# C rows by DMA in the state loop, and SwiGLU by pairs of batches, in a two-layer kernel

### What is the reference?

```python
def _L0_attn_ref(x, W_in, conv_w, conv_b, W_x, W_dt, b_dt, A_log, D, W_out):
    ...
    u = jax.nn.silu(xc.transpose(0, 2, 1))
    dbc = u @ W_x
    delta_r = dbc[..., :dt_rank]
    Bm = dbc[..., dt_rank:dt_rank + d_state]
    Cm = dbc[..., dt_rank + d_state:]
    delta = jax.nn.softplus(delta_r @ W_dt + b_dt)
    A = -jnp.exp(A_log)
    deltaA = jnp.exp(delta[..., None] * A)
    dBu = delta[..., None] * Bm[:, :, None, :] * u[..., None]

    def step(h, inp):
        dA_t, dBu_t, C_t = inp
        h = dA_t * h + dBu_t
        y_t = jnp.einsum('bdn,bn->bd', h, C_t)
        return (h, y_t)
    ...
    y = ys.transpose(1, 0, 2) + u * D
    y = y * jax.nn.silu(res)
    return y @ W_out

def _L0_ffn_ref(x, w_gate, w_up, w_down):
    ...
    def _act_quant(x):
        scale = 127.0 / jnp.clip(jnp.max(jnp.abs(x), axis=-1, keepdims=True), 1e-05)
        xq = jnp.clip(jnp.round(x * scale), -128.0, 127.0) / scale
        return x + jax.lax.stop_gradient(xq - x)

    def _bitlinear(x, w):
        return jnp.einsum('bsi,oi->bso', _act_quant(x), _weight_quant(w))
    gate = jax.nn.silu(_bitlinear(x, w_gate))
    up = _bitlinear(x, w_up)
    return _bitlinear(gate * up, w_down)
```

### Which lines change?

- TensorE drives nine states (4, 5, 7, 8, 9, 11, 12, 13, 15) in place of six; the scaled dt*u has two buffers and is made two states ahead; dt*u is turned ahead of the loop.
- The 16 rows of C are copied once to DRAM and read back, each to all partitions, to places in memory that are free by then; the one-hot matmuls and ScalarE's copies of C go.
- The table of exp and ln is loaded ahead of the copies of `skip`, the second one behind the first pair's turned products.
- SwiGLU goes by pairs of batches: VectorE rounds for batches 0 and 1, GpSimd for 2 and 3; the scales, the products of the second pair, its norms, queries and gate columns move behind the first pair's, into the first batch of the gated attention.
- The idle matmuls (`keep_warm`) are placed anew.

```diff
-BY_PE = tuple(range(5, NS, 2))
+BY_PE = (4, 5, 7, 8, 9, 11, 12, 13, 15)
+BY_B = tuple(n for n in range(NS) if n not in BY_PE)
+C_GROUPS = [(0, 1), (1, 2), (2, 5), (5, 8), (8, 12), (12, NS)]
-FILLS = {"early_in": 24, "ctx_in": 3, "queries": 5, "bc_parts": 16, "hidden": 12, "hidden_rest": 12, "swiglu_out": 4}
+FILLS = {"early_in": 24, "ctx_in": 3, "queries": 5, "bc_parts": 16, "loop": 12, "swiglu_in": 32, "gates": 7, "gates_rest": 4, "gated_in": 13}
...
-        du_B = turn("ssm", [NB, DH, P])
+        du_B = turn("ssm", [2, NB, DH, P])
+        c_region = turn("ssm", [3, T])
         b_tok = sb("b_tok", [P, NB, NS])
+        c_own = sb("c_own", [P, 2, T])
+        c_dram = nc.dram_tensor("c_scratch", (NS, T), F32)
...
-            return 1 if n == 1 else 0
+            return BY_B.index(n) % 2 * 2
+
+        def c_rows(n):
+
+            if n < 2:
+                return c_own[:, n, :]
+            if n < 5:
+                return c_region[:, n - 2, :]
+            if n < 8:
+                return (xn_T[:, :], k_T[:, :], xb[:, :, :].rearrange("p b d -> p (b d)"))[n - 5]
+            if n < 12:
+                return diff[:, n - 8].rearrange("p h k -> p (h k)")
+            return X[n - 9].rearrange("p b d -> p (b d)")
...
+            sp_.wait_ge(S["bc_f32"], 1)
+            sp_.dma_start(c_dram.ap(), bc_f32[NS:BC, :]).then_inc(S["c_out"], 16)
+            sp_.wait_ge(S["c_out"], 16)
+            for n in range(NS):
+                sp_.dma_start(c_rows(n), bass.AP(c_dram, n * T, [[0, P], [1, T]])).then_inc(c_in[c_group(n)], 16)
...
-                pool.wait_ge(S["c_sb"], n + 1)
+                pool.wait_ge(c_in[c_group(n)], c_full(n))
-                done(pool.tensor_tensor(read[:, k % 3, :], state[:, k % 3, :], c_sb[:, n % 2, :], ALU.mult), "read")
+                done(pool.tensor_tensor(read[:, k % 3, :], state[:, k % 3, :], c_rows(n), ALU.mult), "read")
             for i in (3, 4):
                 quantise_weight(i)
+            for b in (2, 3):
+                pool.wait_ge(S["xn"], 2 * NB + 2)
+                pool.wait_ge(S["ln_rstd"], 2 * NB + b + 1)
+                done(pool.tensor_scalar(xn[:, b, :], X[2][:, b, :], mv[:, b, 0:1], rstd[:, b:b + 1],
+                                        ALU.subtract, ALU.mult), "xn")
+            for b in (2, 3):
+                pool.wait_ge(S["q_mul"], 2)
+                link(pool.tensor_scalar(q_rnd[:, b, :], xn[:, b, :], q_mul[:, b:b + 1], ROUND, ALU.mult, ALU.add))
+                done(pool.tensor_scalar(xq[:, b, :], q_rnd[:, b, :], -ROUND, None, ALU.add), "xq")
+            for b in (2, 3):
+                pool.wait_ge(S["h_mul"], 2)
+                link(pool.tensor_scalar(h_rnd[:, b, :], hid[:, b, :], h_mul[:, b:b + 1], ROUND, ALU.mult, ALU.add))
+                done(pool.tensor_scalar(hq[:, b, :], h_rnd[:, b, :], -ROUND, None, ALU.add), "hq")
...
+            act.preload_act_table_set("natural_log_exp_and_others")
             for hf in range(DH):
                 done(act.activation(skip[:, hf, :], ident, ACT.Copy, scale=C("d_skip", hf)), "skip")
             act.wait_ge(S["dbc_ps"], 1)
             done(act.activation(dt_low[96:96 + DTR, :], bank[6][96:96 + DTR, :], ACT.Copy), "dt_sb")
+            act.wait_ge(S["bc_f32"], 1)
             done(act.activation(bc_parts[:, :], bank[6][0:3 * BC, :], ACT.Copy), "bc_hi")
-            act.preload_act_table_set("natural_log_exp_and_others")
-
...
-            def copy_c(n):
-                act.wait_ge(S["c_ps"], n + 1)
-                if n >= 2:
-                    act.wait_ge(S["read"], DH * (n - 1))
-                done(act.activation(c_sb[:, n % 2, :], bank[2][:, :], ACT.Copy), "c_sb")
...
                 i = BY_PE.index(n)
-                if i:
-                    act.wait_ge(S["drive_pe"], DH * i)
-                else:
+                if i >= 2:
+                    act.wait_ge(S["drive_pe"], DH * (i - 1))
+                elif i == 0:
                     act.wait_ge(S["b_tok"], 1)
                     act.wait_ge(S["duT_sb"], DH)
                 for b in range(NB):
-                    ins = act.activation(du_B[:, b].rearrange("p h c -> p (h c)"), du_T[:, b].rearrange("p h c -> p (h c)"),
+                    ins = act.activation(du_B[:, i % 2, b].rearrange("p h c -> p (h c)"), du_T[:, b].rearrange("p h c -> p (h c)"),
                                          ACT.Copy, scale=b_tok[:, b, n:n + 1])
                 done(ins, "du_B")
...
-                if hf == 0 and n:
-                    copy_c(n)
...
+                                        ACT.Copy), "b_tok")
+                if k in (2, 4):
+                    copy_du_T(k // 2 - 1)
+                if hf == DH - 1 and n + 2 in BY_PE:
+                    scale_du(n + 2)
             for b in range(NB):
                 rsqrt_var(2, b)
             act.preload_act_table_set("silu_and_others")
-            act.preload_act_table_set("natural_log_exp_and_others")
-            round_hidden(0)
-            round_hidden(1)
             copy_hq_T(0)
             copy_hq_T(1)
-            round_hidden(2)
-            round_hidden(3)
-            copy_hq_T(2)
-            copy_hq_T(3)
+            act.preload_act_table_set("natural_log_exp_and_others")
...
             rsqrt_var(3, 0)
             rsqrt_var(3, 1)
             copy_xn_T(2, 0)
-            rsqrt_var(3, 2)
             copy_g(0)
-            rsqrt_var(3, 3)
             copy_xn_T(2, 1)
-            copy_xn_T(2, 2)
-            copy_xn_T(2, 3)
             copy_g(1)
-            copy_g(2)
-            copy_g(3)
+            copy_hq_T(2)
...
+                    if b == 0 and g == 1:
+                        rsqrt_var(3, 2)
+                    if b == 0 and g == 2:
+                        copy_hq_T(3)
+                if b == 0:
+                    rsqrt_var(3, 3)
+                    for late in (2, 3):
+                        copy_xn_T(2, late)
+                        copy_g(late)
...
+            dve.wait_ge(S["dbc_ps"], 1)
+            done(dve.tensor_copy(bc_f32[:, :], bank[6][0:BC, :]), "bc_f32")
...
-                moments(2, b)
+                if b:
+                    averaged(b - 1)
+                stats_at = spread_of(2, b)
+            normed(2, 0)
+            averaged(NB - 1)
+            normed(2, 1)
...
+            def rounded(src, mul, rnd, dst, b, ready):
+                link(dve.tensor_scalar(rnd[:, b, :], src[:, b, :], mul[:, b:b + 1], ROUND, ALU.mult, ALU.add))
+                done(dve.tensor_scalar(dst[:, b, :], rnd[:, b, :], -ROUND, None, ALU.add), ready)
+
             dve.wait_ge(S["xn"], 2 * NB + 2)
-            token_steps(xn, q_abs, q_step, q_inv, q_mul, 0, "q_mul",
-                        [lambda: normed(2, 2), lambda: normed(2, 3)])
+            token_steps(xn, q_abs, q_step, q_inv, q_mul, 0, "q_mul")
+            dve.wait_ge(S["q_mul"], 1)
+            for b in (0, 1):
+                rounded(xn, q_mul, q_rnd, xq, b, "xq")
...
             hidden(0)
             hidden(1)
             dve.wait_ge(S["hid"], 2)
-            token_steps(hid, h_abs, h_step, h_inv, h_mul, 0, "h_mul", [lambda: hidden(2)])
+            token_steps(hid, h_abs, h_step, h_inv, h_mul, 0, "h_mul")
+            dve.wait_ge(S["h_mul"], 1)
+            for b in (0, 1):
+                rounded(hid, h_mul, h_rnd, hq, b, "hq")
+            out_scale(0)
+            swiglu_out(0)
+            stats_at = spread_of(3, 0)
+            swiglu_out(1)
+            averaged(0)
+            stats_at = spread_of(3, 1)
+            averaged(1)
+            hidden(2)
+            normed(3, 0)
+            normed(3, 1)
             hidden(3)
...
+            dve.wait_ge(S["hid"], NB)
+            token_steps(hid, h_abs, h_step, h_inv, h_mul, 1, "h_mul", [lambda: maximum(0, 0)])
+            out_scale(1)
+            maximum(0, 1)
+            maximum(0, 2)
+            maximum(0, 3)
+            gate_columns(0)
             shifts(0)
+            swiglu_out(2)
+            moments(3, 2)
...
+                    if b == 0 and g == 1:
+                        swiglu_out(3)
+                        moments(3, 3)
+                    if b == 0 and g == 2:
+                        normed(3, 3)
                     if b + 1 < NB:
                         maximum(b + 1, g)
+                    if b == 0 and g == 0:
+                        normed(3, 2)
+                    if b == 1 and g == 0:
+                        gate_columns(1)
...
+                    ins = pe.transpose(bank[1][:, b * BC:b * BC + BC], bc_f32[:, b * P:b * P + P], ident[0:BC, 0:BC])
+            pe.wait_ge(S["b_tok"], 1)
+            keep_warm(FILLS["loop"], 1)
+            turn_du(0)
             for k in range(NS * DH):
                 n, hf = k // DH, k % DH
-                if k in (2, 4):
-                    turn_du(k // 2 - 1)
-                if hf == 0 and n + 2 < NS and n != 1:
+                if k == 1:
+                    turn_du(1)
+                if hf == 0 and n + 2 in BY_B:
```

(170 more changed lines are left out.)

71 lines of the change are left out of this document (18 added, 53 removed).

### Where does the old version spend its time?

One profiled execution on the slowest core, in us unless ns is written; L12 is line 12 of the kernel. 1 busy time (PEld: TensorE's weight loads), 2 busy tenths in 40 slices (PEclk: granted clock), 3 DMA queues, 4 the chain that ended last, 5 costly groups with the idle time before them and its releaser, 6 DMA issues.

```text
span 252.2 us, 5066 instructions
## 1 busy us (share of the span) xinstructions
PE 204.2 (81%) x1873; PEld 142.4 (56%) x1875; DVE 176.1 (70%) x486; ACT 126.0 (50%) x299; POOL 80.7 (32%) x91
## 2 busy tenths in 40 slices
PE   8998986998899688988927777999999798894213
PEld 5676775887663243434413454688787687772002
DVE  2559476553199999999787665767965777645775
ACT  3432334426695789898267853342343234445421
POOL 7021300002737788878920010000002653541000
PEclk9999999798897999999975789999999799998555
DMA  6999920000003888100000006000000000000001
GB/s 201 421 429 408 417 95 3 1 3 0 3 0 41 93 92 93 15 3 0 1 0 0 0 6 164 0 3 0 0 3 0 0 4 4 0 5 1 0 0 42
DMA packets 6745, 16.07 MB, mean 64 GB/s; under 512 B 321, under 2 KB 5057, under 8 KB 5697
## 3 DMA queue, kind: packets, MB, share of 16 engines
q1 hardware_dynamic: 6432, 15.62, 21.5%
q10 hardware_dynamic: 288, 0.13, 0.2%
HBM read 13.39 MB, written 2.35 MB: 62 GB/s over the span
## 4 chain that ended last, share of the span: by engine, by line
PE 43%; DVE 18%; ACT 14%; POOL 10%; issue 9%; DMA 3%; another core or an unknown queue 2%; SPq 0%; DVEq 0%; POOLq 0%; ACTq 0%
PE bank L1175 36%; POOL region L429 6%; DVE region L976 3%; PE bank L1269 3%; PE bank L1579 3%; DMA ctx_T_sb<-ctx_T 3%; POOL diff L439 2%; ACT region L616 2%; ACT region L584 1%; DVE neg_max L815 1%; DVE diff L823 1%; DVE bank L957 1%; DVE ext L1136 1%; ACT region L499 1%
## 5 line engine op out<-in xcount | busy, mean ns | idle before, releaser
L429 POOL TENSOR_TENSOR region<-region 128x512 f32<-128x512 f32 x31 | 39.1, 1272 | 8.5 <-DVE region L976 7.7
L976 DVE TENSOR_TENSOR_SCAN region<-region,bank 128x512 f32<-128x512 f32 x32 | 37.8, 1208 | 1.5 <-PE bank L1431 1.4
L1175 PE MATMUL bank<-region,early_sb 128*128 128x512 f32 x64 | 31.9, 601 | 0.4
L499 ACT ACTIVATE region<-bank 128x512 f32<-128x512 f32 x32 | 18.7, 594 | 24.1 <-PE bank L1269 24.1
L395 POOL TENSOR_TENSOR xb<-x,rows_sb 128x512 f32<-128x512 f32 x3 | 3.8, 1262 | 71.3 <-DVE x L1074 41.3
L1175 PE MATMUL bank<-ctx_T_sb,region 128*32 128x128 f32 (+1 forms) x288 | 25.1, 311 | 0.7 <-ACT region L673 0.4
L455 ACT ACTIVATE lnv<-mv,eps_col 128x1 f32<-128x1 f32 x24 | 7.0, 291 | 30.0 <-DVE mv L758 28.8
L1269 PE MATMUL bank<-early_sb,diff 128*128 128x128 f32 x128 | 19.9, 287 | 2.2 <-POOL diff L439 1.9
L616 ACT ACTIVATE region<-region,a_neg 128x508 f32<-128x508 f32 x32 | 21.3, 708 | 0.3 <-POOL region L418 0.3
L439 POOL TENSOR_TENSOR diff<-region,neg_max 128x512 f32<-128x512 f32 x16 | 16.5, 1044 | 13.6 <-DVE neg_max L834 8.6
L1175 PE MATMUL bank<-k_T,region 32*128 32x128 f32 x256 | 18.0, 282 | 1.6 <-ACT region L499 1.0
(11 more groups left out here) (210 smaller groups left out, 413.4 us busy)
## 6 DMA issues: line engine op xcount, KB each, us to landing
ctx_sb<-ctx SPq DMA_DIRECT2D x4, 1024.0 KB, 23.5
ctx_T_sb<-ctx_T SPq DMA_DIRECT2D x3, 1024.0 KB, 10.6
late_sb<-late SPq DMA_DIRECT2D x1, 2416.0 KB, 17.9
bias_scratch<-bias_vec SPq DMA_DIRECT2D x1, 2040.0 KB, 24.7
ctx_T_sb<-ctx_T SPq DMA_DIRECT2D x2, 512.0 KB, 6.2
region<-bias_scratch SPq DMA_DIRECT2D x1, 1024.0 KB, 5.7
early_sb<-early SPq DMA_DIRECT2D x1, 512.0 KB, 3.4
region<-taps SPq DMA_DIRECT2D x1, 512.0 KB, 18.6
```

The lines of the kernel that those rows point to most:

```text
L429: done(pool.tensor_tensor(read[:, k % 3, :], state[:, k % 3, :], c_sb[:, n % 2, :], ALU.mult), "read")
L499: done(act.activation(probs_T[:, w % (2 * NG)].rearrange("p h q -> p (h q)"), step_bank(w)[:, :], ACT.Exp, scale=1.0 if w < 16 else -1.0), ...
L976: done(dve.tensor_tensor_scan(state[:, k % 3, :], decay[:, k % NDA, :], bank[3 + k % 3][:, :], 0.0, ALU.mult, ALU.add), "state")
L1175: return pe.matmul(dst, lhsT, rhs, start=start, stop=stop)
```

### How long did it take before?

| | before |
|---|---|
| time, median of 3 runs | 253.54 us (250.65 to 253.81) |
| the profiled execution, its own time | 254.04 us |
| span of the profiled execution | 252.2 us |
| busy PE / DVE / ACT / POOL | 81% / 70% / 50% / 32% of the span |
| L584, ScalarE's copies of C | 16, 9.4 us, mean 588 ns |
| mean granted TensorE clock | 0.906 of full speed |

### What did the forecast say?

In the state loop no engine was taken to have much room; in the first gated batch TensorE was the limit. 2.5 + 1.3 + 5 - 2.5 = 6.3 us of 253.5; predicted 247.4 us, range 243.0 to 252.5.

### Faster or slower?

The kernel now needs 3.6% less time.

The changed kernel took 245.23 us (median of 4 runs, 242.59 to 247.10) against 253.68 us before (4 runs): a ratio of 0.9635 with a 95% interval of 0.9552 to 0.9717. Measured again later, beside other kernels, it took 245.07 us (6 runs, 242.02 to 247.48) against 253.14 us, a ratio of 0.9588 (0.9530 to 0.9645). Its times fall into two groups some 4 us apart, and the profiled execution of each measurement comes from another group (247.10 us with a span of 245.3 us, and 242.90 us with a span of 241.1 us); where one trace is meant, the text says which.

The account below looks back on a forecast made before the run.

Parts of the forecast that it names:

- three gains: Savings summed before the give-back: 2.5 us in the state loop, 1.3 us ahead of it, 5 us behind it.
- table load ahead of the loop: Ahead of the state loop, one table load of 1.28 us leaves the chain, counted as 1.3 us gained.
- the stretch from the end of the state loop to the first exponential of the gated attention: Behind the loop, the first gated exponential comes 5 us sooner, a table load included, with only one pair ahead.
- a danger for the stage behind: Gated stage: lower TensorE clock, with in-order waits for the second pair, takes back the gain; about 259 us, slower 0.06.
- The loop: State loop: eight steps take about 11.1 us, 0.8 less three times, so 2.5 us; first four states keep their pace.
- ScalarE nearly as loaded as before: State loop: ScalarE loses copies of C, gains four scalings; eight decays and twelve scalings take 11.6 us, overlapped.
- What is given back: First gated batch: the second pair's products, norms and queries go where TensorE is the limit, costing about 2.5 us.
- The rivals: Waits and lower clock in the gated stage, or slow C transfers in the loop: about 259 us; over 2% slower 0.06.
- The C rows: State loop: transfers of the C rows, 4 MB, crawl and starve it, about 259 us; slower by over 2% 0.06.

### Why the prediction held, and where its terms were off

The forecast of 247.4 us was 2.2 us above the measured 245.2 us (253.7 before). Of the three gains that it added up two came where it had them, and one, a table load ahead of the loop, gave nothing; that the sum came so close is in part luck. Its terms, one by one:

**The main cause is SwiGLU by pairs of batches together with TensorE's clock at full speed in it.** They shortened the stretch from the end of the state loop to the first exponential of the gated attention from 33.2 us to 25.3. The forecast had 5 us for it, from the order: only one pair of batches ahead of it, a table load off the chain. Measured were 7.9 us. With the changed kernel's 56 idle matmuls of this stretch taken out it took 28.8 and 28.9 us in two traces, so the order by pairs gives 4.3 us, near the forecast; the missing 3.5 us are TensorE's clock, which the forecast named only as a danger for the stage behind and left out of the sum. The granted clock in the stretch was 0.79 before, 1.00 after and 0.64 without the idle matmuls.

The kernel before had 28 idle matmuls of its own in this stretch; with 32 more the old order took 31.5 us at a clock of 0.89, 6.2 us more than the new order as changed, so the order's part is 4.3 or 6.2 us by the idle matmuls with which it is compared. The 3.5 us are not given back in the next stage, which took 28.8 us with and without these idle matmuls. At the end it is 249.15 us without them beside 245.07 us with them in one measurement, and 246.33 beside 245.23 us in another, so how much of the 3.5 us reaches the end is not measured closely. The Trainium skill says of this clock ("TensorE: Matmul & The Clock Gate", Part 1) that "the default state is throttled, and activity releases the throttle". The trace agrees: with TensorE idle for 3.94 us ahead of SwiGLU's first transposition the clock fell and stood at half to 144 us, and with 32 matmuls put into that pause it stayed full. Within the order's 4.3 us, the roundings on VectorE, the table load and the pairs were not told apart.

**The loop** was to gain 2.5 us, from fewer drives on VectorE, with ScalarE nearly as loaded as before. It gained 2.7 us as changed (48.1 to 45.4 and 45.5), but that the two numbers are so close is luck, as the reason was half of the story. With the old six states on TensorE but the C rows by DMA it took 46.5 us, 1.6 less than before: without the copies of C, and with dt*u scaled two states ahead, ScalarE no longer holds up a scan. The three more states take off another 2.6 us where the clock is full from the loop's start on (44.0 us in two traces). As changed, 1.4 to 1.5 us of this are lost again, 1.0 to 1.1 us of them in the first four states, where TensorE's granted clock was still at half (0.50 from 72 to 76 us): ScalarE waits 4 us for TensorE to turn dt*u, and the decays queue behind it. Of that wait 1.4 us (76.66 to 78.08) are 12 idle matmuls that the change put ahead of this turn; what they cost or give was not tried.

**The table load ahead of the loop** was to give 1.3 us because it stood on the chain. This step failed: it gave nothing. From ScalarE's copy of dt (now behind the load, before ahead of it) to GpSimd's first read in the loop it took 8.91 us before and 9.55 and 9.43 us after. The chain of waits shows one path, and two others were as long. Behind the load, ScalarE needs the matmuls of dt, which had run in its shadow; now it waits for them, 0.59 and 0.89 us. VectorE's split of the B rows and its sums after it took 5.0 us from the copy of dt before as after. And the 16 idle matmuls, at half clock, stood ahead of the first row of B: with four of them VectorE's first drive came 0.7 us sooner. In a trace in which the clock was full there, ScalarE waited 0.59 and 0.17 us, VectorE's sums ended after the same 5.0 us, and the first read followed after 8.87 us: no gain, no loss. The Trainium skill ("ScalarE: Activation LUTs", "What ACT_TABLE_LOAD costs") has about 1283 ns for a load, and 2.66 us with a drain. The trace agrees on the load, 1.28 us, and not on the drain: the next activation began 0.02 us after it (64.15 us against 62.85 + 1.28).

**What is given back** in the gated attention was forecast as 2.5 us. It was 2.1 us in both traces (26.7 to 28.8 us up to the fourth batch), at full clock, with TensorE busy for 2.2 us more.

**The rivals** did not come. The C rows, which the change brings by DMA, never kept a read of the loop waiting. The clock did fall behind the gated stage, but only in part of the executions (below), and it did so in the old order too: in an execution of the kernel before with 32 idle matmuls added in SwiGLU the stretch behind it took 55.3 us, in another without them 52.7 us. In the gated stage the clock stayed full in both traces of the changed kernel; in one of a variant with the old six states on TensorE it fell to 0.94 there, and the stage took 30.2 us in place of 28.8.

So 2.7 + 7.9 - 2.1 - 0.6 us (ahead of the loop, in place of the table load's 1.3) is 7.9 us, beside 8.5 us between the medians; the rest is within the scatter of either kernel. The forecast had 6.3 us, and lies this near because its misses partly cancel: 2.9 us too little for the stretch behind the loop, 1.9 us too much for the table load.

### What carries over to other kernels?

A stretch in which the engines hand small pieces to one another can be at half clock of TensorE for most of it, as SwiGLU here without idle matmuls (0.64 on average); read the granted clock by windows before pricing a new order, and give the clock a term of its own. Before counting an operation on the chain of waits as gained, look for the paths that end within its length beside it: here two of them ended with it. Put idle matmuls where nothing waits behind them on TensorE: the 32 in the pause behind the loop paid 3.5 us with the smaller groups, while most of the 16 ahead of the loop, at half clock, stood in the way of the first drive.

### What did the hardware show beside this?

The clock fell in one execution and not in another of the same program. Windows of the changed kernel around the start of the self-attention, first in the execution with a span of 245.3 us, then in that of 241.1 us (us from the span's start, length, busy us of PE, its weight loads, DVE, ACT and POOL with the number of their instructions, granted clock, DMA share, GB/s):

```profile
188.00:192.00 4.00, 3.25 (x19) 2.69 (x21) 3.08 (x20) 1.53 (x4) 3.50 (x4) 0.80 0.01 4
192.00:196.00 4.00, 4.00 (x27) 3.78 (x26) 2.19 (x19) 0.60 (x1) 1.04 (x1) 0.50 0.00 0
196.00:200.00 4.00, 4.00 (x79) 3.38 (x81) 2.76 (x19) 1.36 (x3) 2.01 (x2) 0.84 0.01 2
```

```profile
187.00:191.00 4.00, 3.28 (x33) 2.83 (x33) 3.05 (x20) 1.53 (x4) 3.48 (x4) 1.00 0.02 4
191.00:195.00 4.00, 4.00 (x62) 3.43 (x62) 3.71 (x28) 1.93 (x4) 2.08 (x2) 1.00 0.01 2
195.00:199.00 4.00, 3.52 (x71) 2.84 (x64) 1.47 (x14) 1.16 (x4) 2.04 (x2) 1.00 0.01 4
```

Both come out of the same pause (GpSimd adds a bias and prepares the differences). From the fourth batch's first exponential to the first gelu it is 54.57 us in the first and 51.42 us in the second: 3.15 us, more than the loop's whole gain. Why the clock fell in one and not in the other was not tried.
